# A token tower with attention and routed experts on one core: a reordered front, a value bias applied after the division, six count products

## The chip, the cores and the metric

One core of a Trainium2 chip runs the whole kernel. The time is device microseconds from launch to end, the median of three runs; the profile is one execution, with times from the start of its span. The engines are TensorE (matmuls, with PEld for its weight loads), VectorE (DVE), ScalarE (ACT), GpSimd (POOL) and SyncE (SP), which here only issues DMAs.

## The reference, cut to what matters

8 sequences of 1024 tokens go through three layers.

```
h = concat(fine_embed[x], softmax(cluster_w.T[x] + cluster_b) @ coarse_w)    # 64 + 64 columns
a = silu(_ln(_layernorm(h)))
q, k = _ln(a @ w_q + b_q, g_q, be_q) / sqrt(128), _ln(a @ w_k + b_k, g_k, be_k)
v = a @ w_v + b_v
o = softmax(q_h k_h^T) v_h              # 8 heads of 16 columns, per sequence
h = h + silu(o) @ w_o + b_o
n = _layernorm(h)
p, idx = top_k(softmax(n @ router.T), 2)         # 64 experts, capacity 128
pos = how many earlier (token, choice) pairs took the same expert
y = gelu(n @ w1.T + b1) @ w2.T + b2              # the same weights for every expert
out = h + y * sum(p where pos < 128)
```

The rows of the softmax sum to one, so a bias added to every value comes out of the attention as the same bias.

## The kernel before

The 8192 tokens are 16 chunks `u` of 512 tokens (four tiles of 128). The work has three stages.

**The front** embeds chunks 0 to 3 (two sequences) in slots `v` = 0 to 8, one after the other. Each engine walks through its own list, and in one slot it handles different steps of different chunks. For a chunk: GpSimd gathers the table's rows (L506, four DMAs) and takes roots (L523, L531); VectorE does logits, statistics and norms; ScalarE the exponentials, tanh, copies and scalings; TensorE transposes, `project_qk` and `project_v` (L868, psO in the front, psE later), and `transpose_qk`. q and k are cut into three bf16 parts: ScalarE rounds (L1199, L1204), VectorE (chunks 0, 1) or GpSimd (chunks 2, 3) subtracts. SP stores the parts to DRAM (`store_parts`, L642) and loads them back, 16 rows of each head at a time, as six pairs of terms of q and k (`first_terms`, L184 and L185, 12 DMAs for a half of the sequence), so that one bf16 product of 96 rows gives scores near fp32.

From slot 6 on come the first 48 **maxima**: `score_maximum` (L910) multiplies 128 queries with 512 keys into one of the banks psM, `find_max` (L1495) reduces it on VectorE. 16 units of this (with both halves of the keys, 32) are one set. The banks are used in turn, two of them for the first 48 units and three after; the third, psM[2], serves the front as a bank of q and k before that. A set's maxima are joined, split by GpSimd into three bf16 parts, transposed (L1516), stored by SP (`place_maxima`, L671) and, once stored, loaded as three more rows of the queries (L677), so that the scores of the loop come out with the maximum taken off.

**The loop** has 256 steps of 4 units, 32 steps for a sequence. In each unit TensorE makes a product of scores (L932, into psS), and one of maxima 12 steps ahead (L910); ScalarE takes the exponential (L1211), VectorE the maximum; once a step, TensorE multiplies the probabilities of the step before with the values (L947, into psO; a column of ones gives the sums). Chunks 4 to 15 are embedded on the side, one per 15 steps, at fixed quarters of a step (`embed_late` on each engine). `add_bias` (L124) starts a bank with a product of ones and the three bf16 parts of a bias. SP's list for the loop is written out by step: `store_out` at steps 1, 9, ..., `place_maxima` at steps 5, 13, ..., the terms of the next sequence at steps 8, 10, 22 and 25 of each 32, its values at 27; at step 236 it loads the tail's first inputs (four chunks of o_in, inv_in and h_in, L196 to L202). Engines and SP go through their lists in order: a wait holds everything behind it.

**The tail** takes the chunks in pairs: `divide` (L1611) halves the attention's output and divides it by the sums, ScalarE takes tanh (L1258), `t_silu` (L1618), `project` (L986), norm, router, choice of the experts, `count` (L1016 to L1021), `weigh`, and the feed-forward (L1030, L1286, L1043). VectorE's part of it begins with step 244, when there are no more maxima to find; TensorE and ScalarE do chunks 0 to 3 up to the router between the last scores. `count` multiplies the marks of the chosen experts with a triangle (`later`) and with ones, to count the choices ahead of each token and those of the whole chunk.

## Time and profile before

| | |
|---|---|
| three runs | 1052.67, 1052.79, 1050.95 us; median 1052.67 |
| the profiled execution | 1051.55 us; its span 1049.4 us |
| mean granted clock of TensorE | 0.977 |
| TensorE, matmuls | 987.9 us busy, 94% of the span |
| VectorE | 915.3 us, 87% |
| ScalarE | 790.9 us, 75% |
| GpSimd | 236.5 us, 23% |
| chain that ended last | TensorE 76%, VectorE 9%, issue 6%, ScalarE 3%, GpSimd 3%, DMA 2% |

Busy shares are means over the three stages; what a wait costs is read in its own stage. In a timeline a row is a run of like instructions: start, the time from the first start to the last end, engine, line, operation, result and operands, count, and in brackets the idle time of the engine before it with the work that ended that.

### The profile page before, as it was taken

The numbers are of one execution on the slowest core, as the hardware profiler recorded it, in microseconds if no ns is written. First come the engines' busy times: TensorE is split into PE (matmuls) and PEld (weight loads), VectorE is DVE, ScalarE is ACT, GpSimd is POOL, SyncE is SP. The second block draws the span as 40 slices with busy tenths as digits, with TensorE's granted clock in tenths as the row PEclk, the third lists the DMA queues.
The fourth block names the chain that finished last, engine by engine and source line by source line (L and its number), as shares of the span: only waits on it lengthen the run. The fifth ranks groups of instructions, "written<-read, shape, count | busy, mean of one in ns | idle before, by whom it ended". The sixth has DMA issues, their size and how long they took to land.

```text
span 1049.4 us, 29665 instructions
## 1 busy us (share of the span) xinstructions
PE 987.9 (94%) x11952; PEld 466.1 (44%) x11952; DVE 915.3 (87%) x2346; ACT 790.9 (75%) x1521; POOL 236.5 (23%) x365
## 2 busy tenths in 40 slices
PE   2768999999999999999999999999999798999998
PEld 1522343434343434434443434434444333778776
DVE  4769999999989999999999999989999775989874
ACT  5631889788887879888888878788887678667662
POOL 6642122223232314232232212120000011111100
PEclk9965999999999999999999999999999999999999
DMA  3274425343616162516151615152250401362101
GB/s 93 87 193 86 75 45 102 66 93 63 112 57 104 57 114 76 87 61 114 54 104 48 112 46 95 54 123 62 37 96 16 132 13 61 110 195 84 41 22 41
DMA packets 80629, 84.73 MB, mean 81 GB/s; under 512 B 22308, under 2 KB 58217, under 8 KB 80489
## 3 DMA queue, kind: packets, MB, share of 16 engines
q1 hardware_dynamic: 78444, 78.64, 33.8%
q0 software_dynamic: 2048, 4.20, 1.7%
q8 instruction: 94, 1.54, 0.7%
q14 instruction: 43, 0.35, 0.1%
HBM read 48.14 MB, written 34.60 MB: 79 GB/s over the span
## 4 chain that ended last, share of the span: by engine, by line
PE 76%; DVE 9%; issue 6%; ACT 3%; POOL 3%; DMA 2%; SPq 1%; DVEq 0%; POOLq 0%; ACTq 0%
PE psS L932 18%; PE psM L910 18%; PE psO L947 17%; PE psS L1030 5%; DVE b_neg_max L1495 5%; PE psS L1043 3%; PE psO L1043 2%; ACT prob L1211 2%; PE psE L863 2%; DMA max_rows<-mpart_t 1%; PE psE L892 1%; PE psE L124 1%; PE psM L986 1%; PE psE L879 1%; PE psE L846 1%
## 5 line engine op out<-in xcount | busy, mean ns | idle before, releaser
L1495 DVE TENSOR_REDUCE b_neg_max<-psM 128x1 f32<-128x512 f32 x1024 | 645.3, 681 | 52.9 <-PE psM L910 42.6
L1211 ACT ACTIVATE prob<-psS 128x512 f32<-128x512 f32 x1024 | 547.9, 601 | 153.4 <-PE psS L932 148.3
L910 PE MATMUL psM<-ks,qs 96*32 96x512 bf16 x4096 | 413.9, 391 | 13.8 <-DMA ks<-qk_parts 5.8
L932 PE MATMUL psS<-qs,ks 99*32 99x512 bf16 x4096 | 401.7, 382 | 13.9 <-DMA qs<-max_rows 7.8
L947 PE MATMUL psO<-prob,vs 128*17 128x512 f32 x2048 | 266.3, 594 | 1.4 <-ACT prob L1211 1.0
L910 PEld LDWEIGHTS psM<-ks,qs 96*32 96x32 bf16 x4096 | 111.4, 96 | 217.3 <-DVE b_neg_max L1495 126.7
L932 PEld LDWEIGHTS psS<-qs,ks 99*32 99x32 bf16 x4096 | 111.5, 96 | 196.5 <-ACT prob L1211 82.7
L1286 ACT ACTIVATE prob<-psS,b_sb 128x512 f32<-128x512 f32 x64 | 43.9, 687 | 44.7 <-PE psS L1030 44.7
L947 PEld LDWEIGHTS psO<-prob,vs 128*17 128x17 f32 x2048 | 54.8, 97 | 47.5 <-ACT prob L1211 9.1
L557 POOL CAST mpart<-b_both_max 128x16 bf16<-128x16 f32 x32 | 6.3, 198 | 272.5 <-DVE b_both_max L1501 272.5
L506 POOL DMA_INDIRECT a_emb<-in_table,idx_all x64 | 63.4, 990 | 18.7 <-issue 16.9
L1030 PE MATMUL psS<-y_t,w_sb 128*128 128x512 f32 x128 | 60.6, 596 | 0.0
L536 POOL TENSOR_TENSOR a_rs<-a_rs,neg_half 128x4 f32<-128x4 f32 x24 | 24.2, 1008 | 158.8 <-DVE a_rs L1466 158.8
L543 POOL TENSOR_TENSOR a_qk_rest<-a_qk_full,a_qk_part 128x512 f32<-128x512 f32 x28 | 32.0, 1159 | 102.6 <-ACT a_qk_part L1199 102.6
L618 POOL TENSOR_TENSOR c_rstd<-c_var_eps,neg_half 128x4 f32<-128x4 f32 x16 | 18.0, 1123 | 129.3 <-DVE c_var_eps L1646 129.3
L548 POOL TENSOR_TENSOR a_qk_part<-a_qk_rest,a_qk_part 128x512 bf16<-128x512 f32 x28 | 32.0, 1161 | 55.2 <-ACT a_qk_part L1204 55.2
L1043 PEld LDWEIGHTS psS<-w_sb,prob 128*128 128x128 f32 x256 | 29.9, 192 | 0.6 <-issue 0.3
L1043 PEld LDWEIGHTS psO<-w_sb,prob 128*128 128x128 f32 x256 | 29.9, 192 | 0.3
L1043 PE MATMUL psO<-w_sb,prob 128*128 128x128 f32 x256 | 29.9, 275 | 0.0
L1043 PE MATMUL psS<-w_sb,prob 128*128 128x128 f32 x256 | 29.9, 275 | 0.0
L1153 ACT ACTIVATE o_in<-a_emb,a_offset,a_rs 128x128 f32<-128x128 f32 x64 | 27.7, 494 | 2.4 <-POOL a_offset L525 2.3
L1030 PEld LDWEIGHTS psS<-y_t,w_sb 128*128 128x128 f32 x128 | 21.8, 191 | 17.0 <-issue 14.9
(170 smaller groups left out, 920.9 us busy)
## 6 DMA issues: line engine op xcount, KB each, us to landing
qk_parts<-a_qk_part SPq DMA_DIRECT2D x48, 256.0 KB, 3.3
qs<-qk_parts SPq DMA_DIRECT2D x192, 64.0 KB, 4.2
ks<-qk_parts SPq DMA_DIRECT2D x90, 128.0 KB, 4.6
o_cols<-ot SPq DMA_DIRECT2D x32, 256.0 KB, 2.1
v_rows<-a_vrow SPq DMA_DIRECT2D x16, 272.0 KB, 2.5
vs<-v_rows SPq DMA_DIRECT2D x8, 544.0 KB, 6.3
h_rows<-a_emb SPq DMA_DIRECT2D x16, 256.0 KB, 2.8
o_in<-o_cols SPq DMA_DIRECT2D x16, 256.0 KB
```

Source lines behind the costliest of these rows:

```text
L506: nc.gpsimd.indirect_dma_start(out=emb[u % EMBS][:, t, :], out_offset=None, in_=table, in_offset=bass.IndirectOffsetOnAxis(ap=c["idx_all"] ...
L543: nc.gpsimd.tensor_tensor(rest[u % 2][:, a, :], full[u % 2][:, a, :], part[0][u % STORED][:, a, :], ALU.subtract).then_inc(rest_done, 1)
L548: nc.gpsimd.tensor_tensor(part[2][u % STORED][:, a, :], rest[u % 2][:, a, :], part[1][u % STORED][:, a, :], ALU.subtract).then_inc(part2_d ...
L910: last = nc.tensor.matmul(psM[max_bank[n]][q * HP:(q + 1) * HP, :], qs[buf][0:DATA_ROWS, half, hh, at + q * HP:at + (q + 1) * HP], ks[buf] ...
L932: last = nc.tensor.matmul(psS[unit % SRING][q * HP:(q + 1) * HP, :], ks[buf][0:ROWS, GH * gb + head, tile * P + q * HP:tile * P + (q + 1) ...
L947: last = nc.tensor.matmul(psO[HP * hh:HP * hh + VW, :], vs[buf][:, tile, GH * gb + hh, :], prob[step % PRING][:, hh, :], start=tile == 0, ...
L1030: nc.tensor.matmul(psU[k % 2][:, :], c["w1"][:, k * P:(k + 1) * P], y_t[u % WAYS][:, :], start=True, stop=True).then_inc(up_done, 1)
L1043: last = nc.tensor.matmul(psD[u % 2][:, t * DIM:(t + 1) * DIM], hid[u % WAYS][:, k, t * P:(t + 1) * P], c["w2"][:, k, :], start=False, sto ...
L1153: last = nc.scalar.activation(xn[i][:, t, :], emb[u % EMBS][:, t, :], ACT.Identity, bias=offset[i][:, t:t + 1], scale=rs[i][:, t:t + 1])
L1211: nc.scalar.activation(prob[step % PRING][:, head, :], psS[unit % SRING][:, :], ACT.Exp).then_inc(score_free, 1)
L1286: nc.scalar.activation(hid[u % WAYS][:, k, :], psU[k % 2][:, :], ACT.Gelu, bias=c["b1"][:, k:k + 1]).then_inc(gelu_done, 1)
L1495: nc.vector.tensor_reduce(neg_max[e % 2][:, half_keys, unit:unit + 1], psM[max_bank[n]][:, :], AX.X, ALU.max, negate=True).then_inc(max_fr ...
```

## The change

It has five parts, all in one diff.

- The bias of the values is no longer added by TensorE in `project_v`. It is loaded as a column `v_shift`, halved once, and added by VectorE in `divide`, as a second operation that waits for the first. The bias tiles are 4 x 128 columns wide in place of 5 x 128.
- In the front, ScalarE issues half of the loads of the first terms (six of twelve, for each half of the sequence) at the end of slot 4 and in the midst of slot 6. GpSimd takes its roots ahead of its subtractions and two gathers later in each slot. TensorE transposes q and k ahead of the maxima of its slot.
- The first maxima use two banks for 16 units only, then three.
- SP issues the second turn of terms at step 14 in place of 10, then at 24 and the values at 26 in place of 25 and 27; the tail's first inputs at step 238 in place of 236, behind `place_maxima` of step 237.
- `count` makes its products with six instructions in place of eight. The total for the chunk lies in the 64 columns behind the counts.

```diff
-        c["bias_parts"] = keep("bias_parts", [BIAS_ROWS, 5 * DIM], BF16)
+        c["v_shift"] = keep("v_shift", [P, 1])
+        c["bias_parts"] = keep("bias_parts", [BIAS_ROWS, 4 * DIM], BF16)
...
-        b = n % MFIRST if n < FIRST_UNITS else n % MRING
+        b = n % MFIRST if n < MAXES else n % MRING
...
             for v in range(SLOTS_A):
+                if v + 1 < FRONT + 2:
+                    gather(v + 1, (0, 1))
+                root_back(v - 3)
+                if front(v - 1):
+                    root_front(v - 1)
                 if BY_DVE <= v - 4 < FRONT:
                     subtract_part0(v - 4, 0)
                     subtract_part0(v - 4, 1)
                 if v + 1 < FRONT + 2:
-                    gather(v + 1, (0, 1))
-                    gather(v + 1, (2,))
-                root_back(v - 3)
-                if front(v - 1):
-                    root_front(v - 1)
-                if v + 1 < FRONT + 2:
-                    gather(v + 1, (3,))
+                    gather(v + 1, (2, 3))
...
-                load_first_terms(sp, half, qk_parts, qs[0], ks[0], first_loaded[half])
+                load_first_terms(sp, half, range(0, len(Q_TERMS), 2), qk_parts, qs[0], ks[0], first_loaded[half])
...
-                    if at == 10:
+                    if at == 14:
                         next_terms(batch + 1, 0, 1)
...
-                    if at == 25:
+                    if at == 24:
                         next_terms(batch + 1, 1, 1)
-                    if at == 27:
+                    if at == 26:
                         next_values(batch + 1)
...
-                if step == LAST + 5 * SET + 4:
+                if step == LAST + 5 * SET + 6:
...
-                    add_bias(nc, c, dst[:, :], 2 * DIM, DIM)
                     for t in range(TILES):
                         last = nc.tensor.matmul(dst[:, t * DIM:(t + 1) * DIM], sx_t[u % WAYS][:, t * P:(t + 1) * P],
-                                                c["w_qkv"][:, 2 * DIM:], start=False, stop=t == TILES - 1)
+                                                c["w_qkv"][:, 2 * DIM:], start=True, stop=True)
...
-                    dst = psR[u % 2]
-                    nc.tensor.matmul(dst[:, 1, :], c["later"][:, :], marks, start=True, stop=False)
-                    for t in range(1, TILES):
-                        nc.tensor.matmul(dst[:, 1, t * EXPERTS:], c["ones"][:, :], marks[:, 0:(TILES - t) * EXPERTS],
-                                         start=False, stop=t == TILES - 1)
-                    for t in range(TILES):
-                        last = nc.tensor.matmul(dst[:, 0, 0:EXPERTS], c["ones"][:, :], marks[:, t * EXPERTS:(t + 1) * EXPERTS],
-                                                start=t == 0, stop=t == TILES - 1)
+                    ahead = psC[u % 2]
+                    nc.tensor.matmul(ahead[:, 0:TILES * EXPERTS], c["later"][:, :], marks, start=True, stop=False)
+                    nc.tensor.matmul(ahead[:, TILES * EXPERTS:], c["ones"][:, :], marks[:, (TILES - 1) * EXPERTS:], start=False, stop=False)
+                    nc.tensor.matmul(ahead[:, EXPERTS:TILES * EXPERTS], c["ones"][:, :], marks[:, 0:(TILES - 1) * EXPERTS],
+                                     start=False, stop=False)
+                    for t in range(2, TILES + 1):
+                        last = nc.tensor.matmul(ahead[:, t * EXPERTS:], c["ones"][:, :], marks[:, 0:(TILES + 1 - t) * EXPERTS],
+                                                start=False, stop=t == TILES)
...
             for v in range(SLOTS_A):
                 if v and front(v):
                     transpose_exp(v)
-                maxima_first(v, 0)
                 if front(v - 3):
                     transpose_qk(v - 3, 0)
                     transpose_qk(v - 3, 1)
                 if v and front(v):
                     coarse(v)
+                maxima_first(v, 0)
...
+            def first_terms(half):
+                act.wait_ge(parts_stored[half], 16 * PARTS)
+                load_first_terms(act, half, range(1, len(Q_TERMS), 2), qk_parts, qs[0], ks[0], first_loaded[half])
...
                     round_rest(v - 4, 1)
+                if v == 6:
+                    first_terms(1)
...
                     round_full(v - 3, 1)
+                if v == 4:
+                    first_terms(0)
...
-                    nc.vector.scalar_tensor_tensor(out=half_o[u % 2][:, :], in0=o_in[w][:, :], scalar=0.5, in1=inv_in[w][:, :],
-                                                   op0=ALU.mult, op1=ALU.mult).then_inc(o_done, 1)
+                    nc.vector.scalar_tensor_tensor(out=o_in[w][:, :], in0=o_in[w][:, :], scalar=0.5, in1=inv_in[w][:, :],
+                                                   op0=ALU.mult, op1=ALU.mult).then_inc(o_divided, 1)
+                    dve.wait_ge(o_divided, u + 1)
+                    nc.vector.tensor_scalar(half_o[u % 2][:, :], o_in[w][:, :], c["v_shift"][:, 0:1], None, ALU.add).then_inc(o_done, 1)
```

## Rows read from the trace of the kernel before

**Rows 1.** The page's slices, 40 of 26.2 us: TensorE's busy tenths and granted clock.
```profile
PE   2768999999999999999999999999999798999998
...
PEclk9965999999999999999999999999999999999999
```

**Rows 2.** Timeline of VectorE, the weights at the start.
```profile
6.32 0.42 DVE L1366 TENSOR_REDUCE w_mean<-w_qkv 128x2 f32<-128x256 f32 x1 [4.98 <-DMA bias<-in_b]
...
11.30 1.01 DVE L1389 COPY bias_parts<-bias_part 1x640 bf16<-1x640 bf16 x3
```

**Rows 3.** Timeline of SP's queue, first and last of the twelve first loads.
```profile
55.00 0.34 SPq L184 DMA_DIRECT2D qs<-qk_parts  x1
...
60.06 0.43 SPq L185 DMA_DIRECT2D ks<-qk_parts  x1
```

**Rows 4.** Timeline of GpSimd, the subtraction of chunk 2.
```profile
60.08 2.26 POOL L543 TENSOR_TENSOR a_qk_rest<-a_qk_full,a_qk_part 128x512 f32<-128x512 f32 x2 [8.47 <-ACT a_qk_part L1199]
```

**Rows 5.** Timeline of VectorE from 57 to 94 us.
```profile
57.66 1.29 DVE L1489 TENSOR_TENSOR a_qk_part<-a_qk_rest,a_qk_part 128x512 bf16<-128x512 f32 x2 [0.47 <-ACT a_qk_part L1204]
63.97 0.69 DVE L1473 TENSOR_TENSOR a_qk<-psS,a_rs 128x512 f32<-128x512 f32 x1 [5.02 <-POOL a_rs L531]
...
65.17 5.53 DVE L1495 TENSOR_REDUCE b_neg_max<-psM 128x1 f32<-128x512 f32 x8
72.46 17.18 DVE L1495 TENSOR_REDUCE b_neg_max<-psM 128x1 f32<-128x512 f32 x25 [1.76 <-PE psM L910]
...
93.81 0.23 DVE L1516 STREAM_TRANSPOSE mpart_t<-mpart 128x64 bf16<-128x64 bf16 x1
```

**Rows 6.** Timeline of TensorE from 63 to 100 us.
```profile
63.15 1.05 PE L910 MATMUL psM<-ks,qs 96*32 96x512 bf16 x8 [5.80 <-DMA ks<-qk_parts]
...
69.89 1.12 PE L892 MATMUL psS<-ident,a_qk 128*128 128x128 f32 x4
...
99.32 0.64 PE L932 MATMUL psS<-qs,ks 99*32 99x512 bf16 x4
```

**Rows 7.** Timeline of ScalarE, copy_v of chunk 3.
```profile
56.51 0.60 ACT L1180 ACTIVATE a_vrow<-psO 128x512 f32<-128x512 f32 x1 [4.06 <-PE psO L879]
```

**Rows 8.** Timeline of VectorE in the loop, four maxima without idle time.
```profile
803.66 2.48 DVE L1495 TENSOR_REDUCE b_neg_max<-psM 128x1 f32<-128x512 f32 x4
```

**Rows 9.** Timeline of TensorE in the loop, one of twelve value bias products.
```profile
150.42 0.39 PE L124 MATMUL psE<-bias_parts,ones 65*128 65x512 bf16 x1
150.65 1.06 PE L879 MATMUL psE<-w_qkv,h_in 128*128 128x128 f32 x8
```

**Rows 10.** Timeline of SP's queue: first tail load, store and loads of maxima.
```profile
816.19 0.66 SPq L196 DMA_DIRECT2D o_in<-o_cols  x1
...
827.31 0.33 SPq L671 DMA_DIRECT2D max_rows<-mpart_t  x1
837.11 1.87 SPq L677 DMA_DIRECT2D qs<-max_rows  x3
```

**Rows 11.** Timeline of TensorE around its idle time at 834 us.
```profile
832.15 1.04 PE L947 MATMUL psO<-prob,vs 128*17 128x512 f32 x8
...
840.41 0.62 PE L932 MATMUL psS<-qs,ks 99*32 99x512 bf16 x4 [6.35 <-DMA qs<-max_rows]
...
842.09 1.88 PE L947 MATMUL psO<-prob,vs 128*17 128x512 f32 x8
```

**Rows 12.** Timeline of VectorE in the tail.
```profile
855.25 1.25 DVE L1611 SCALAR_TENSOR_TENSOR half_o<-o_in,inv_in 128x512 f32<-128x512 f32 x2
...
890.35 0.29 DVE L1684 TENSOR_SCALAR chosen<-marked 128x256 bf16<-128x256 f32 x1
...
913.60 0.42 DVE L1692 TENSOR_TENSOR before<-psM,carry 128x256 f32<-128x256 f32 x1 [0.32 <-PE psM L1021]
```

**Rows 13.** Window of one tail pair: busy PE, PEld, DVE, ACT, POOL; clock; DMA.
```profile
913.01:933.09 20.08, 20.08 (x142) 15.92 (x140) 18.23 (x84) 14.10 (x25) 2.79 (x4) 1.00 0.64 188
```

**Rows 14.** Timeline of TensorE, start of the tail.
```profile
892.91 0.63 PE L996 MATMUL psM<-ident,y 128*128 128x128 f32 x4 [1.24 <-DVE y L1732]
```

More of the change, by code:

```diff
@@ L101, in build @@
         c["w_qkv"] = keep("w_qkv", [P, 3 * DIM])
-        c["bias"] = keep("bias", [BIAS_ROWS, 5 * DIM])
-        c["bias_parts"] = keep("bias_parts", [BIAS_ROWS, 5 * DIM], BF16)
+        c["bias"] = keep("bias", [BIAS_ROWS, 4 * DIM])
+        c["v_shift"] = keep("v_shift", [P, 1])
+        c["bias_parts"] = keep("bias_parts", [BIAS_ROWS, 4 * DIM], BF16)
         c["cluster_b"] = keep("cluster_b_sb", [P, CLUSTERS])
@@ L172, in load_terms, with load_first_terms @@
         sp.dma_start(ks[r, heads, :], part(1, K_TERMS[i])).then_inc(loaded, 16)
-def load_first_terms(sp, half, qk_parts, qs, ks, loaded):
+def load_first_terms(engine, half, terms, qk_parts, qs, ks, loaded):
     at = slice(half * BANK, (half + 1) * BANK)
@@ L180, in part @@
         return qk_parts[0, a, n].rearrange("(h d) n -> d h n", d=HD)[:, 0:GH, at]
-    for i in range(len(Q_TERMS)):
+    for i in terms:
         r = slice(i * HD, (i + 1) * HD)
-        sp.dma_start(qs[r, half, 0:GH, :], part(0, Q_TERMS[i])).then_inc(loaded, 16)
-        sp.dma_start(ks[r, 0:GH, at], part(1, K_TERMS[i])).then_inc(loaded, 16)
+        engine.dma_start(qs[r, half, 0:GH, :], part(0, Q_TERMS[i])).then_inc(loaded, 16)
+        engine.dma_start(ks[r, 0:GH, at], part(1, K_TERMS[i])).then_inc(loaded, 16)
 def load_values(sp, batch, v_rows, vs, v_loaded):
@@ L279, in run @@
     bias_mean = setting_up.enter_context(nc.sbuf_tensor("bias_mean", [BIAS_ROWS, 2], F32))
-    bias_rest = setting_up.enter_context(nc.sbuf_tensor("bias_rest", [BIAS_ROWS, 5 * DIM], F32))
-    bias_part = [setting_up.enter_context(nc.sbuf_tensor(f"bias_part{n}", [BIAS_ROWS, 5 * DIM], BF16)) for n in range(PARTS)]
+    bias_rest = setting_up.enter_context(nc.sbuf_tensor("bias_rest", [BIAS_ROWS, 4 * DIM], F32))
+    bias_part = [setting_up.enter_context(nc.sbuf_tensor(f"bias_part{n}", [BIAS_ROWS, 4 * DIM], BF16)) for n in range(PARTS)]
     setting_up.close()
@@ L342, in run @@
     psR = [r[:, :].rearrange("p (j n) -> p j n", j=2) for r in (psM[2], psE)]
+    psC = [r[:, BANK - (TILES + 1) * EXPERTS:] for r in (psM[2], psE)]
     max_bank, max_before = max_banks()
@@ L412, in run @@
     o_loaded, h_loaded = inputs["o_loaded"], inputs["h_loaded"]
+    o_divided = late("o_divided")
     o_done = late("o_done")
@@ L1392, in weights @@
                 nc.vector.tensor_scalar(c["shift"][:, 0:1], c["shift"][:, 0:1], QSCALE, None, ALU.mult).then_inc(gain_scaled, 1)
+                nc.vector.tensor_scalar(c["v_shift"][:, :], c["v_shift"][:, :], 0.5, None, ALU.mult).then_inc(v_shift_halved, 1)
             def logits(u):
@@ L1589, in _ @@
             dve.wait_ge(v_copied, FRONT)
+            dve.wait_ge(v_shift_halved, 1)
             nc.vector.memset(psO[:, :], 0.0).then_inc(out_cleared, 1)
```

14 lines of the change are left out of this document (7 added, 7 removed).

## The prediction

> **What bounds the kernel now.** I read the page's slices first, then the timeline of each engine where the diff touches it. In the slices [rows 1] the reader is to see three stages. Up to about 100 us TensorE is far from full and its granted clock falls to 0.6 and 0.5 in the third and fourth slice: the front, with the embedding of four chunks and the first 48 maxima. From there TensorE stands at 9 in almost every slice: the loop. The end is full on TensorE again: the window of one pair of the tail gives TensorE 20.08 us of 20.08 and VectorE 18.23 [rows 13]. So in the loop and in the tail a microsecond of TensorE counts and VectorE has little room; in the front a wait counts. One hole stands in the loop: TensorE idles 6.35 us until 840.41, for rows of maxima [rows 11].
>
> **The start.** VectorE begins with the weights when the seventh load of its group lands, at 6.32 [rows 2]. The change takes one load out of that group; loads leave SP's queue 0.46 us apart (the pitch of the later ones [rows 3]), so some 0.4 us. The bias tiles shrink from 640 to 512 columns in six kinds of operation, which fill most of the 6 us from there to the end of the last, the three copies, at 12.31 [rows 2]. A fifth of their columns, less what an operation costs however short it is, I estimate at 0.7 us, from 0.3 to 0.9; a third tiny scaling may cost 0.1 back. Together 1.0 us earlier, from 0.6 to 1.3. VectorE has no idle time between there and its first logits, so the whole front starts that much earlier. The value bias product that goes from the front adds a little on TensorE; I leave it inside the range.
>
> **The front.** In the old order, two things hold the first maxima. SP issues its twelve loads of the first terms from 55.00 to 60.49 one by one, and TensorE starts on them at 63.15 [rows 3, 6]. And VectorE's last two norm_back wait until 63.97 for GpSimd's root, which stands behind the subtraction of chunk 2, 60.08 to 62.30 [rows 4, 5]; VectorE's first maxima are queued behind them, so they start at 65.17. After eight of them TensorE does eight transposes (69.89 on, 1.97 us in all), and VectorE idles 1.76 us [rows 5, 6].
>
> In the new order GpSimd takes the root of chunk 3 ahead of that subtraction, some 5 us earlier, and this wait is gone. What is late next is VectorE's own subtraction for chunk 1 (57.66 to 58.95 [rows 5]), which waits for ScalarE. ScalarE now waits for the stored parts (SP's first load at 55.00 shows when they land; 54.0 in the new order) and issues six loads. The trace has no load issued by ScalarE; the nearest row is SP's issue, 0.43 us, 0.46 apart [rows 3]: 2.8 us, to 56.8. Behind them on ScalarE stand copy_v of chunk 3 (56.51 now, after 4.06 us of idle time that hide most of this [rows 7]), round_rest and the scalings, and behind those VectorE's subtraction. So that step stays about where it is, at 58.95 to 59.1. Then norm_back of chunk 3 (1.29 us), transposes (1.97) and the first product (0.6): VectorE's first maximum at 63.0, where it was at 65.17. The loads land at 59.8 or so and are not what is waited for. For an issue at nothing VectorE starts at 61.5; for one of 1.1 us, as long as one of GpSimd's subtractions (2.26 for two [rows 4]), which is far off, at 67.
>
> Now the 48 maxima. With two banks one takes 0.69 us (17.18 for 25 [rows 5]); unhampered, as in the loop, 0.60 (2.48 for four, less the overlap of 0.08 [rows 8]). The change gives three banks from the 17th on: 16 x 0.695 + 32 x 0.60 = 30.3 us and 0.3 us of small operations, against 35.1 from 65.17 to 100.3, since the hole of 1.76 us goes too. The end comes at 93.6. The rows of maxima have their own chain: transpose at 93.81, scores at 99.32, 5.5 us [rows 5, 6]. In the new order the transpose comes after 39 maxima at 88.0, so the scores can start at 93.5 too. The loop starts 99.32 - 93.4 = **5.9 us earlier**, from 2 (dear issues) to 8 (free ones). The second half's loads, needed at 74, land near 70.
>
> **The loop.** Twelve value bias products go. One stands from 150.42 to 150.65 with TensorE busy on both sides [rows 9], 0.23 us; 12 x 0.23 = **2.8 us**. If VectorE took the place of TensorE just there, half of it.
>
> **The hole.** SP issues twelve loads of 256 KB for the tail from 816.19 [rows 10]. The rows of maxima go out behind them at 827.31, and the next step, which needs them stored, is issued at 837.11 only; TensorE gets them at 840.41 after 6.35 us of idle time [rows 10, 11]. Slower products follow: the four groups from 840.41 to 842.09 take 1.68 us, and the eight on the values 1.88 us after it; before the hole the same eight take 1.04. So the lower level costs another 0.84 us on the values and about as much on the four, for they show 0.62 us where 512 columns in bf16 show 0.39 at the full clock [rows 9]. Together 6.35 + 1.7 = 8.1 us. The change puts these loads two steps later, which on SP is behind this store of maxima: they begin when its loads are out, at about 830.7 on the old scale. The hole goes: **8.1 us**, at least 6.3. What the loads then meet is the last store of maxima; see the rivals. The other moves on SP (the second turn of terms from step 10 to 14 and so on) put loads behind stores of maxima as well and I cost them at nothing: the terms are needed at step 20, six steps of some 3 us later, against 9 issues of 0.46 and a few us of landing.
>
> **The tail.** Each of 16 divides gets a second operation on VectorE with a wait for the first. The first stays as it is: 1.25 us for two [rows 12]. For the added one the trace has a tensor_scalar of 256 columns at 0.29 us and the scalar_tensor_tensor of 512 at about 0.65 [rows 12]. By the first, doubled in columns only, 0.43 us, and with 0.1 for the wait that breaks the overlap 0.5 each; by the second 0.75. I take 0.5, as the nearer row is the same operation. Where it lies on the path: at 855.25 ScalarE waits for the first two divides, and the scores for ScalarE: 0.9 us. The third and fourth have room. The fifth and sixth stand ahead of the choices and of the y for which TensorE idles 1.24 us until 892.91 [rows 14]: 0.9 us more. Then two more fall into one pair where VectorE idles only 0.32 us at 913.60 [rows 12]: some 0.4 us. After that a pair has 20.08 - 18.23 = 1.85 us of idle VectorE [rows 13] for 1.0 of new work: hidden. Sum **2.2 us** of loss, and 4.2 at 0.75 each.
>
> The Trainium skill's page "VectorE: DVE Perf Modes", section "The perf-mode tier table (the rule you actually need)", lets fp32 tensor_scalar in SBUF run at two elements a cycle, and two-tensor operations at one. The row agrees for an immediate scalar (256 columns in 0.29 us, where the two-tensor addition of 256 at 913.60 takes 0.42 [rows 12]); none here shows 512 columns with a scalar per partition. By the page the loss stays at 2.2 us; at one element a cycle it would be the 4.2.
>
> The count products fall from eight to six with 896 columns before and after (by the diff), so only what a product costs beside its columns can go: 0.23 us for 512 columns [rows 9] leaves 0.02 at 2.4 GHz, 32 x 0.02 = 0.6 us at most; I put 0.3.
>
> **Sum.** -5.9 - 2.8 - 8.1 + 2.2 - 0.3 = **-14.9 us**. The profiled execution took 1051.55 us (span 1049.4 and 2.15 around it), which is 1.1 below the median 1052.67 and inside the three runs. So 1036.7 from it and 1037.8 from the median; I say **1037.0**.
>
> **Rivals.**
> (a) ScalarE's issues are dear. Against: SP's are 0.43. At 1.1 us the first maxima come at 67 and the front gives 2 us in place of 5.9: 1041.
> (b) The hole moves to the last set. The tail's loads took 20.9 us in all (816.19 to 837.1 [rows 10]); put at 830.7 they end at 851.6, and the last store of maxima, issued just ahead of the first divides (855.25 [rows 12], 847.1 without the hole), waits behind them. From that store's end TensorE got its rows 3.3 us later (837.11 to 840.41), so at 855 here, and it wants them eight steps of some 2.6 us and TensorE's own later work after the hole, near 857. For: only 2 us of room. With the loads 5 us slower a hole of 3 us: 1040.
> (c) VectorE becomes the bound in the tail (0.75 us or more for the new operation, which uses up 1.5 of 1.85 us a pair): 1039 to 1041.
> (d) The change doesn't do what it says: SP's queue still has the loads ahead of the rows, the hole stays. Against: the order in the diff. 1045.
> (e) Slower than before. The clock stays low into the loop. It is 0.5 at the end of the front [rows 1] and TensorE's first products of the loop take 0.64 us at 99.32 [rows 6]; a step of eight such groups and the values (1.04 us [rows 11]) then costs some 2.6 us more. Six such steps beyond those of now eat the 15 us; ten end near 1063 (1037 + 26). Against: TensorE is as dense at the start of the new loop as it was, and by the slices it came back soon after [rows 1].
>
> **How the numbers follow.** The forecast with its own spread 0.6 (1034 to 1040); (a) 0.1; (b) 0.11; (c) 0.09; (d) 0.05; (e) 0.03; 0.02 for small moves that cancel. The range goes from 1033 (free issues, cheap operation) to 1043, which leaves out (d), (e) and the worst sums. A difference of 0.2% (2 us) is about what a measurement of this kernel can tell. Faster 0.94, same 0.02, slower 0.04.
>
> **What would show it.** First maximum on VectorE near 63 and then 0.60 us apart from the 17th; first scores near 93.4; no idle time of TensorE above 1 us for maxima after 800; L879 right behind the maxima's products; the added operation at 0.42 to 0.5 us; PE still full in each pair of the tail. I am wrong if the maxima start after 65, if a hole opens ten steps later, or if VectorE is full in the pairs of the tail.

## The result, and the profile after

| | before | after |
|---|---|---|
| median | 1051.81 us (4 runs) | 1043.9 us (4 runs, 1042.87 to 1046.01) |
| ratio, 95% interval | | 0.9923 [0.9911, 0.9935] |
| the profiled execution, its span | 1051.55, 1049.4 | 1042.87, 1041.0 |
| mean granted clock of TensorE | 0.977 | 0.976 |

The change makes the kernel 8.1 us faster, where 14.9 had been worked out; 1043.9 lies just above the range. Line numbers of the kernel after are 1 to 13 higher than before (maxima L911, scores L933, values L948, project_v L880, find_max L1505, divide L1622 and L1625, residual L1639, tanh L1263, exponential L1216).

First the page's slices of the kernel after, TensorE's busy tenths and granted clock, beside [rows 1]: the same three stages, and the 7 of before in slice 32 (the hole) is a 9.

```profile
PE   2779999999999999999999999999999988999998
...
PEclk9965999999999999999999999999999999999999
```

To see where the time went, one event was compared that stands in both traces once for each set of 8 steps: the transpose of its maxima on VectorE (L1516 before, L1526 after), 32 of them. The lead of the kernel after, that is by how much earlier the event comes, is 5.67 us at the first, 3.87 at the second, 5.22 at that of step 188, 4.24 at the next, 4.11 at the last before the hole, 12.31 at the last of all (step 244), and 8.4 at the end. So there are two gains (front, hole), one slow gain (the loop) and three losses: in the first steps, ahead of step 192, and from step 244 on. Each is shown below.

The front: timeline of VectorE in the kernel after, to be held against [rows 5].

```profile
62.27 11.21 DVE L1505 TENSOR_REDUCE b_neg_max<-psM 128x1 f32<-128x512 f32 x16 [2.63 <-PE psM L911]
74.30 10.26 DVE L1505 TENSOR_REDUCE b_neg_max<-psM 128x1 f32<-128x512 f32 x17 [0.81 <-PE psM L911]
...
88.14 0.23 DVE L1526 STREAM_TRANSPOSE mpart_t<-mpart 128x64 bf16<-128x64 bf16 x1
```

The first maximum comes at 62.27 (65.17 before; 63.0 was forecast), 16 units take 11.21 us (0.70 each, two banks) and the 17 behind them 10.26 (0.60, three banks), and the transpose stands at 88.14 (88.0 was forecast). TensorE in the same kernel, beside [rows 6]:

```profile
94.29 0.62 PE L933 MATMUL psS<-qs,ks 99*32 99x512 bf16 x4 [1.67 <-DMA qs<-max_rows]
...
99.36 1.61 PE L948 MATMUL psO<-prob,vs 128*17 128x512 f32 x8
100.79 0.40 PE L933 MATMUL psS<-qs,ks 99*32 99x512 bf16 x4
```

The scores follow 6.15 us after that transpose, not 5.5, and TensorE has nothing else to do for 1.67 us. Then its products stay at the slow level (granted clock 0.50, the lower of TensorE's two levels, 1.2 and 2.4 GHz) to about 100.5, 6.2 us after the first scores; before, it was to 103.1, 3.8 us after them.

The loop: TensorE in the kernel after, one of twelve project_v, beside [rows 9].

```profile
146.25 0.39 PE L911 MATMUL psM<-ks,qs 96*32 96x512 bf16 x4
146.57 1.16 PE L880 MATMUL psE<-w_qkv,h_in 128*128 128x128 f32 x8
147.66 0.40 PE L933 MATMUL psS<-qs,ks 99*32 99x512 bf16 x4
```

From the start of the bias product to the scores behind it 1.21 us passed before (150.42 to 151.63); now it is 1.09 from the start of L880. The product of 0.23 us is gone and 0.12 of it is won. The weight loads (PEld) of the same place, before and after:

```profile
150.42 1.09 PEld L879 LDWEIGHTS psE<-w_qkv,h_in 128*128 128x128 f32 x8
```

```profile
146.57 0.97 PEld L880 LDWEIGHTS psE<-w_qkv,h_in 128*128 128x128 f32 x8 [0.43 <-DVE a_qk L1483]
```

Before, the eight loads began together with the bias product and took 1.09 us; now they begin with their own first product and take 0.97. So it is the loads' row that shrank by 0.12, and the rest of the bias product (0.11 of its 0.23 us) had run while the loads behind it were under way.

Ahead of step 192: SP's queue in the kernel after, then TensorE's wait there, first in the kernel before, then in the kernel after.

```profile
694.83 2.48 SPq L644 DMA_DIRECT2D qk_parts<-a_qk_part  x3
697.41 0.41 SPq L673 DMA_DIRECT2D max_rows<-mpart_t  x1
699.89 1.82 SPq L679 DMA_DIRECT2D qs<-max_rows  x3
```

```profile
707.33 0.40 PE L932 MATMUL psS<-qs,ks 99*32 99x512 bf16 x4 [1.23 <-DMA qs<-max_rows]
```

```profile
703.09 0.40 PE L933 MATMUL psS<-qs,ks 99*32 99x512 bf16 x4 [2.21 <-DMA qs<-max_rows]
```

The maxima's store stands behind three stores of parts of chunk 15, before and after. The wait of 1.23 us is now one of 2.21.

The hole: SP's queue in the kernel after, beside [rows 10].

```profile
823.21 0.33 SPq L673 DMA_DIRECT2D max_rows<-mpart_t  x1
826.16 1.82 SPq L679 DMA_DIRECT2D qs<-max_rows  x3
828.35 0.66 SPq L196 DMA_DIRECT2D o_in<-o_cols  x1
...
843.05 0.32 SPq L673 DMA_DIRECT2D max_rows<-mpart_t  x1
848.78 1.87 SPq L679 DMA_DIRECT2D qs<-max_rows  x3
```

The store goes out ahead of the tail's loads, and TensorE's 6.35 us of idle time [rows 11] and the slow products behind them are gone: the lead grows by 8.2 us in this set. The last store of maxima now waits 5.7 us for its landing behind the loads (843.05 to 848.78, 1.45 before); TensorE has no wait for it.

The tail: VectorE at step 244 in the kernel after, beside the first row of [rows 12]; then TensorE there, first in the kernel before, then in the kernel after.

```profile
842.95 0.65 DVE L1622 SCALAR_TENSOR_TENSOR o_in<-o_in,inv_in 128x512 f32<-128x512 f32 x1
843.63 0.49 DVE L1625 TENSOR_SCALAR half_o<-o_in,v_shift 128x512 f32<-128x512 f32 x1
844.03 0.69 DVE L1622 SCALAR_TENSOR_TENSOR o_in<-o_in,inv_in 128x512 f32<-128x512 f32 x1
```

```profile
857.70 0.40 PE L932 MATMUL psS<-qs,ks 99*32 99x512 bf16 x4 [0.64 <-ACT prob L1211]
...
859.69 1.03 PE L947 MATMUL psO<-prob,vs 128*17 128x512 f32 x8
```

```profile
846.44 0.40 PE L933 MATMUL psS<-qs,ks 99*32 99x512 bf16 x4 [1.67 <-ACT prob L1216]
...
847.99 1.04 PE L933 MATMUL psS<-qs,ks 99*32 99x512 bf16 x8
848.81 1.92 PE L948 MATMUL psO<-prob,vs 128*17 128x512 f32 x8
```

A divide now takes 1.08 us from start to start (about 0.6 before). ScalarE waits for it with two tanh, and TensorE for ScalarE: 1.67 us, where it was 0.64. After it the eight products on the values take 1.92 us in place of 1.03: the slow level again (granted clock 0.51, shown below), in a stretch where nothing had been expected.

### The profile page after: what moved, and what is told of

Read it like the earlier page. It is cut to its first block, busy times and chain, and to the rows that moved or that the text cites. A ratio compares the mean times of both kernels' runs of the same rounds, so it can differ in the third digit from the quotient of the medians.

```text
span 1041.0 us, 29587 instructions
## 1 busy us (share of the span) xinstructions
PE 986.8 (95%) x11904; PEld 463.9 (45%) x11904; DVE 919.7 (88%) x2363; ACT 790.4 (76%) x1521; POOL 236.2 (23%) x365
## 4 chain that ended last, share of the span: by engine, by line
PE 74%; DVE 11%; issue 6%; ACT 3%; POOL 2%; DMA 2%; SPq 1%; ACTq 0%; DVEq 0%; POOLq 0%
PE psS L933 19%; PE psM L911 18%; PE psO L948 17%; DVE b_neg_max L1505 5%; PE psS L1031 5%; PE psS L1044 2%; PE psO L1044 2%; PE psE L865 2%; ACT prob L1216 2%; PE psE L893 1%; PE psE L880 1%; DMA max_rows<-mpart_t 1%; PE psM L987 1%; DMA qs<-max_rows 1%; PE psE L848 1%
## 5 line engine op out<-in xcount | busy, mean ns | idle before, releaser
L1505 DVE TENSOR_REDUCE b_neg_max<-psM 128x1 f32<-128x512 f32 x1024 | 642.9, 681 | 48.4 <-PE psM L911 39.4
L1216 ACT ACTIVATE prob<-psS 128x512 f32<-128x512 f32 x1024 | 547.8, 601 | 150.0 <-PE psS L933 144.1
L911 PE MATMUL psM<-ks,qs 96*32 96x512 bf16 x4096 | 414.2, 393 | 4.1 <-DVE b_neg_max L1505 3.4
L933 PE MATMUL psS<-qs,ks 99*32 99x512 bf16 x4096 | 402.5, 383 | 11.3 <-ACT prob L1216 7.1
L948 PE MATMUL psO<-prob,vs 128*17 128x512 f32 x2048 | 267.0, 595 | 1.4 <-ACT prob L1216 1.0
L911 PEld LDWEIGHTS psM<-ks,qs 96*32 96x32 bf16 x4096 | 111.7, 97 | 205.9 <-DVE b_neg_max L1505 121.0
L933 PEld LDWEIGHTS psS<-qs,ks 99*32 99x32 bf16 x4096 | 111.6, 96 | 196.5 <-ACT prob L1216 85.4
L948 PEld LDWEIGHTS psO<-prob,vs 128*17 128x17 f32 x2048 | 54.7, 97 | 48.2 <-ACT prob L1216 9.6
```

What stands on the lines that cost most here:

```text
L911: last = nc.tensor.matmul(psM[max_bank[n]][q * HP:(q + 1) * HP, :], qs[buf][0:DATA_ROWS, half, hh, at + q * HP:at + (q + 1) * HP], ks[buf] ...
L933: last = nc.tensor.matmul(psS[unit % SRING][q * HP:(q + 1) * HP, :], ks[buf][0:ROWS, GH * gb + head, tile * P + q * HP:tile * P + (q + 1) ...
L948: last = nc.tensor.matmul(psO[HP * hh:HP * hh + VW, :], vs[buf][:, tile, GH * gb + hh, :], prob[step % PRING][:, hh, :], start=tile == 0, ...
L1216: nc.scalar.activation(prob[step % PRING][:, head, :], psS[unit % SRING][:, :], ACT.Exp).then_inc(score_free, 1)
L1505: nc.vector.tensor_reduce(neg_max[e % 2][:, half_keys, unit:unit + 1], psM[max_bank[n]][:, :], AX.X, ALU.max, negate=True).then_inc(max_fr ...
```

## Experiments

Ratios are against runs of the kernel before on the same chip; a microsecond figure is the ratio's distance from 1, times 1052.4. Where two changed kernels are compared, the difference of their ratios and that of their medians are given; "the change" then stands for 0.9923 and 1043.9.

| kernel | median, us | ratio [95%] |
|---|---|---|
| hole_alone | 1045.11 | 0.9928 [0.9915, 0.9942] |
| front_alone | 1047.58 | 0.9959 [0.9945, 0.9973] |
| vbias_alone | 1054.32 | 1.0021 [1.001, 1.0031] |
| vbias_back | 1040.59 | 0.9885 [0.987, 0.99] |
| no_added_op | 1040.16 | 0.9892 [0.9877, 0.9907] |
| loads_on_sp | 1043.85 | 0.9928 [0.9914, 0.9941] |
| turn_early | 1042.62 | 0.9919 [0.9906, 0.9933] |
| maxima_ahead | 1040.62 | 0.9893 [0.9878, 0.9908] |
| after_again (the change itself) | 1044.05 | 0.9925 [0.9911, 0.9938] |
| bias_in_tail | 1039.84 | 0.9885 [0.987, 0.9899] |
| tanh_split | 1035.77 | 0.9847 [0.9834, 0.9859] |
| bias_in_loop | 1037.55 | 0.9858 [0.9843, 0.9872] |

The theory at the outset: hole and front do what was said; the value bias (the product taken out of `project_v`, the operation added to `divide`) costs more than it gives, because the waits that it lengthens are followed by slow products. The rival: these are waits alone, and slow products come at random or from other parts. (The expectations call the wait ahead of step 192 that of step 196; it is the same one.)

### The parts one by one

**hole_alone**, the kernel before with one number changed:

```diff
-                if step == LAST + 5 * SET + 4:
+                if step == LAST + 5 * SET + 6:
```

> The kernel before with one number changed: the tail's first loads go out at step 238 of the loop in place of 236, behind the maxima's store. Theory (the hole is worth what the trace shows, 6.35 us of idle TensorE and the slow products behind it): 8.2 us faster than before, 1043.6, and TensorE waits nowhere above 1.5 us for rows of maxima after 800. Rival (the loads now stand ahead of the last set's store and take part of it back as a new wait): 5 us faster or less, and the trace shows TensorE idle for rows of maxima at the last set.

Measured: 7.6 us faster [6.1 to 8.9]. TensorE waits nowhere for rows of maxima after 800, so the rival falls. The hole of before is not always 6.35 us: it was 4.18 in the trace of front_alone and 5.03 in that of vbias_alone. This trace tells one more thing. Its front is that of the kernel before, instruction for instruction, and yet it is 0.46 us later at the first transpose and 1.62 at the second: executions differ by so much in the front and the first steps, and no loss there that is smaller can be read from one trace.

**front_alone**, the kernel before with the front's edits only:

```diff
-        b = n % MFIRST if n < FIRST_UNITS else n % MRING
+        b = n % MFIRST if n < MAXES else n % MRING
...
+                if v == 4:
+                    first_terms(0)
```

> The kernel before with the reordered front alone (half of the first loads on ScalarE, GpSimd's roots first, transposes ahead of the maxima, three banks from the 17th maximum). Theory A (what the front gains is 4.1 us at the first scores, 5.0 less the 0.9 that comes from the smaller bias tiles, and 1.2 of it is lost again because TensorE's products stay at the slow level longer at the start of the loop): 3 us faster than before, 1048.8; 2 us if the longer wait before step 196 comes with it. Theory B (the loop's start is no slower for the front, the loss came with the missing bias products): 4.1 us faster, 1047.7. The prediction's own terms for these edits, 5.9 less 1.0, gave 4.9 faster.

Measured: 4.3 us faster [2.8 to 5.8]. Theories A and B and the prediction's 4.9 all lie inside; the front gives about what was said of it, and the run does not tell A from B. The wait ahead of step 192 is 1.46 us here, so it does not come with the front.

**vbias_alone**, the kernel before with the value bias moved and nothing else:

```diff
-                    add_bias(nc, c, dst[:, :], 2 * DIM, DIM)
...
+                    dve.wait_ge(o_divided, u + 1)
+                    nc.vector.tensor_scalar(half_o[u % 2][:, :], o_in[w][:, :], c["v_shift"][:, 0:1], None, ALU.add).then_inc(o_done, 1)
```

> The kernel before with the value bias moved to the tail alone (column, smaller bias tiles, no bias product in project_v, the added operation in divide). The prediction's terms: -1.0 at the start, -2.8 in the loop, +2.2 in the tail, so 1.6 us faster. Theory from the trace of the changed kernel: -0.9 at the start, -1.35 in the loop (0.11 us for each of twelve products, as the first weight load that the bias product covered now shows), +3.9 in the tail (1.0 of waiting at step 244, 1.7 of slow products behind it, 1.2 later): 1.7 us slower, 1053.5. If the slow products at step 244 come from another part of the change, it is within 0.3 us of before.

Measured: 2.2 us slower [1.1 to 3.3]. By the prediction's terms it should have been 1.6 faster; this is the part that failed. The three parts add up to -9.7 us, the whole measured -7.9 to -8.1, which their intervals allow. The other moved loads of SP and the six counts are in none of the three.

**vbias_back**, the changed kernel with that part undone.

```diff
+                    add_bias(nc, c, dst[:, :], 2 * DIM, DIM)
...
-                    nc.vector.tensor_scalar(half_o[u % 2][:, :], o_in[w][:, :], c["v_shift"][:, 0:1], None, ALU.add).then_inc(o_done, 1)
```

> The changed kernel with the value bias put back into project_v (and the divide as it was); all else stays. Theory from the trace: 1.7 us faster than the changed kernel, so about 1042.2, some 9.6 faster than before; at step 244 TensorE has no idle time above 0.7 us and no slow products behind it. By the prediction's terms it would be 1.6 us slower than the changed kernel, 1045.5.

Measured: 1040.59, 12.1 us faster than before and 3.3 (medians) to 4 us (ratios) faster than the change. From this side too, the value bias is a loss, and twice the 1.7 us that was expected, since that sum had nothing for the wait ahead of step 192. Hole and front alone add up to 11.9 us, so the other moved loads and the six counts, which this kernel has too, are worth nothing that can be seen. Its trace has one wait of 0.63 us at step 244 and no slow products there, and ahead of step 192 it waits 1.32 us. Its timeline of SP, to be held against the three rows of the kernel after above:

```profile
697.16 1.77 SPq L642 DMA_DIRECT2D qk_parts<-a_qk_part  x3
699.04 0.45 SPq L671 DMA_DIRECT2D max_rows<-mpart_t  x1
701.21 1.82 SPq L677 DMA_DIRECT2D qs<-max_rows  x3
```

From the first store of parts to the loads of the maxima it is 4.05 us here and 5.06 there. All kernels in which the maxima stand behind the parts fall on one of these two sides, by the value bias alone:

| | with the bias product (before, hole_alone, front_alone, vbias_back) | without (after, after_again, vbias_alone, no_added_op, loads_on_sp, turn_early) |
|---|---|---|
| parts' first store to maxima's loads | 4.05 to 4.31 us | 4.99 to 5.79 us |
| TensorE's wait ahead of step 192 | 1.23 to 1.46 us | 2.14 to 2.99 us |
| lead lost in that set | 0 to 0.23 us | 0.92 to 3.32 us |
| a packet of 16 KB on the queue `q8 instruction` starts, from the parts' first store | 0.10 to 0.24 us ahead of it | 0.85 to 1.81 us behind it |

Where more is lost than the wait itself, the granted clock is 0.50 behind it. SP's order is the same on both sides; what differs is the last row. Beside the program's own transfers the profile lists a DMA queue named `q8 instruction`, which in these traces moves one packet of 16 KB about every 9 us in the loop. Here is the DMA view of the 6 us from the first store of parts (GB/s in 40 slices; the queue's packets, MB and share), first of the kernel after, then of vbias_back, where the packet has started 0.24 us earlier and so is not counted:

```profile
GB/s 0 0 0 0 0 27 382 314 287 362 341 314 321 341 321 314 96 14 20 27 307 341 328 382 312 198 38 27 20 21 6 0 0 0 0 0 0 0 0 0
...
q8 instruction: 1, 0.02, 1.4%
```

```profile
GB/s 0 0 0 0 0 7 314 314 328 348 321 157 307 341 307 382 348 335 341 369 355 305 159 15 0 0 0 0 0 0 0 0 0 0 0 9 16 2 1 1
```

In the kernel after the packet runs from 0.91 to 2.24 us, and then the stores move 96 GB/s and less for 0.6 us, where it is above 300 in vbias_back. In four of the six traces without the bias product it starts within 1 us of the first store, and the longer it takes (1.31, 1.33, 1.62, 1.83 us), the later the second store lands (3.99, 4.09, 4.44, 4.78 us); in the other two it starts later and the third store is late. So the stores are held up by this packet, as far as ten traces can tell; no run moves the packet by itself, and that it comes later because 16 bias products are gone from TensorE's list is not shown.

### The costs one by one

**no_added_op**: the changed kernel, divide as before and no product either, so that the value bias is left out and the output is not that of the reference.

```diff
-                    nc.vector.tensor_scalar(half_o[u % 2][:, :], o_in[w][:, :], c["v_shift"][:, 0:1], None, ALU.add).then_inc(o_done, 1)
```

> The changed kernel without the added operation of the tail: divide writes half_o directly, as before; the value bias is left out of the computation altogether. It separates the price of the added operation from what the missing bias products give. Theory (the operation costs 1.0 us of waiting at step 244, 1.2 us later in the tail, and in some executions another 1.7 us of slow products): 2.2 to 3.9 us faster than the changed kernel, 1040.0 to 1041.7. The prediction's terms: 2.2 faster, 1041.7. Rival (the loss in the tail has another cause, the moved loads or the longer wait of SP): less than 1 us faster, and TensorE still idles more than 1 us at step 244.

Measured: 1040.16, 3.3 us (ratios) to 3.7 us (medians) faster than the change. TensorE's wait at step 244 is 0.64 us, so the rival falls. From step 244 to the end the five traces without the added operation (hole_alone, front_alone, vbias_back, no_added_op, bias_in_loop) gain or lose at most 0.1 us against the kernel before. That holds with eight count products (the first two) and with six, so taking two out is worth nothing that can be seen.

**after_again**, the changed kernel once more.

> The changed kernel itself, beside the three below on the same chip, as their point of reference: 1043.9 again, within 1 us. Theory (its idle times of 1.67, 2.2 and 1.68 us for rows of maxima and for ScalarE are there in each execution, the slow products behind them not in each): the two waits at step 196 and step 244 are there again; behind them products of scores of 0.62 or 0.66 us in one or both places.

Measured: 1044.05. Both waits are there (2.14 and 1.67 us), but the products are at full speed behind both, where slow ones had been expected behind one at least. Windows of the profile behind the second: length, busy PE, PEld, DVE, ACT and POOL, granted clock, DMA share, GB/s; first the kernel after, then this run.

```profile
848.00:850.00 2.00, 2.00 (x17) 0.60 (x20) 1.93 (x5) 1.08 (x2) 0.00 (x0) 0.51 0.02 6
```

```profile
848.00:850.00 2.00, 2.00 (x28) 0.75 (x26) 1.86 (x4) 1.28 (x3) 0.00 (x0) 1.00 0.00 0
```

The same instructions, the same wait, and a clock of 0.51 or 1.00. From step 244 to the end this trace loses 2.3 us, the first 3.9. So the added operation costs 2.3 us, and what was lost beyond that is clock. Held against vbias_back, product by product, the 2.3 us are 1.0 at step 244, 0.8 around the wait for y (0.42 of it that wait, the rest just ahead of it) and 0.4 some 24 us later. In the seven traces with the wait of 1.67 or 1.68 us, slow products stand behind it in five.

**loads_on_sp**: the changed kernel, ScalarE's loads given back to SP.

```diff
-                load_first_terms(sp, half, range(0, len(Q_TERMS), 2), qk_parts, qs[0], ks[0], first_loaded[half])
+                load_first_terms(sp, half, range(len(Q_TERMS)), qk_parts, qs[0], ks[0], first_loaded[half])
...
-                if v == 4:
-                    first_terms(0)
```

> The changed kernel with all twelve loads of the first terms on SP again and none on ScalarE. Theory (the first maxima wait for the transposes of chunk 3, and ScalarE's 2.8 us of issues only hold copy_v and what follows): within 1 us of the changed kernel, 1043 to 1045; the last load is issued near 58.6 and lands near 61.2, while the transposes end at 61.6. Rival (the halved issue time is what brings the first maxima forward): TensorE waits for the loads, its first product comes 1.5 us or more later, 1045.5 or more.

Measured: 1043.85, no change. TensorE's first product of maxima, in its timeline:

```profile
61.68 1.04 PE L911 MATMUL psM<-ks,qs 96*32 96x512 bf16 x8 [1.72 <-DMA ks<-qk_parts]
```

It stands at 61.60 in the kernel after. With ScalarE free the transposes are done early and the loads are waited for; with ScalarE issuing it is the other way round, and both end at the same moment. The Trainium skill's page "Perfetto Trace Analysis", section "DMA Optimizations", says that spreading DMAs over the engines that can issue them may help where the making of descriptors is the bottleneck. Here it gained nothing: the six issues taken from SP, 0.45 us each on ScalarE, hold up ScalarE's own chain by as much.

**turn_early** and **maxima_ahead**, two repairs of the changed kernel, one edit each:

```diff
-TURN_AFTER = 38
+TURN_AFTER = 34
```

> The changed kernel with the first set's transpose after 35 maxima in place of 39. Theory A (in the changed kernel the first scores wait 1.67 us for their rows of maxima, TensorE having nothing else to do): the wait goes and the loop starts 1.6 us earlier, 1042.3. Theory B (the idle time is also what brings the slow products in the first 6 us of the loop): the slow level ends earlier as well, 2.8 us faster, 1041.1. Rival (the maxima themselves end the front): no change within 0.5 us.

```diff
-                embed_late(step)
                 if step % SET == SET - LEAD % SET + 1 and step + LEAD <= STEPS + 1:
                     place_maxima((step + LEAD) // SET - 1)
+                embed_late(step)
```

> The changed kernel with one swap in SP's list for the loop: in each step the maxima's store and loads come ahead of the stores of the parts of q and k. Theory (before step 196 the maxima stand behind three stores of parts of chunk 15, and TensorE idles 1.23 us before and 2.21 after the change for its rows): that wait goes, 1.2 to 2.2 us faster than the changed kernel, 1041.7 to 1042.7. Rival (the wait is the landing of the loads, not their place): no change.

turn_early: 1042.62; its gain over the change, 0.4 us by the ratios and 1.3 by the medians, is within the uncertainty. In its trace the wait is 0.38 us in place of 1.67 and full speed is back at about 97.0 (100.5 there); the lead at the second transpose is 6.23 in place of 3.87, more than the wait alone, as theory B says. One trace would not carry that, but of the traces with the front's edits and without the bias product, the three with this edit (with bias_in_tail and tanh_split below) have a lead of 6.0 to 6.8 there, the five without it 2.9 to 4.8. The same execution lost 2.86 us ahead of step 192.

```profile
93.01 0.62 PE L933 MATMUL psS<-qs,ks 99*32 99x512 bf16 x4 [0.38 <-DMA qs<-max_rows]
...
97.56 1.04 PE L948 MATMUL psO<-prob,vs 128*17 128x512 f32 x8
```

maxima_ahead: 1040.62, 3.2 to 3.3 us faster than the change, above the 1.2 to 2.2 that the wait alone would give. There is no wait for maxima ahead of step 192; SP's queue there:

```profile
693.23 0.32 SPq L673 DMA_DIRECT2D max_rows<-mpart_t  x1
694.66 2.14 SPq L679 DMA_DIRECT2D qs<-max_rows  x3
696.85 1.64 SPq L644 DMA_DIRECT2D qk_parts<-a_qk_part  x3
```

The lead doesn't fall there but grows by 1.4 us, since the wait of 1.23 that the kernel before has is gone too.

### Waits or clock

**bias_in_tail**: both repairs together on the changed kernel (the two edits above).

> The changed kernel with both repairs: the first set's transpose after 35 maxima, and the maxima ahead of the parts in SP's list; the value bias stays in the tail. Theory: the 3.3 us of the second repair and about 1.3 of the first add up, 1039.3; the wait of 1.68 us at step 244 stays, with slow products behind it. Rival (the repairs take away the same loss): 1040.6, as the better of the two alone.

Measured: 1039.84, 0.8 us faster than maxima_ahead alone. That lies between the theory (1039.3) and the rival (1040.6), and the intervals allow both. In its trace the lead is 17.27 us at step 244, and 5.1 of it are lost from there on: slow products behind the wait of 1.68 us, and again near 880 behind a wait for y (1.66 us, 1.24 in [rows 14]).

**tanh_split**: the same, and one tanh a step later.

```diff
                 if step == 52:
                     t_tanh(0)
+                if step == 53:
                     t_tanh(1)
```

> The same as the one before, and ScalarE takes tanh of chunk 1 one step later (step 245, behind four more exponentials), so that only one divide with its added operation is waited for at step 244. Theory A (the wait alone costs): 1.0 us faster than the one before, 1038.3. Theory B (the slow products go with the wait): 2.0 to 2.7 faster, 1036.6 to 1037.3. Rival (the wait moves to the projection of chunk 1 a step later): no change, 1039.3.

Measured: 1035.77, some 4 us faster than bias_in_tail, more than either theory, and 16.1 faster than before (ratio 0.9847): the fastest of all. The two traces differ by 3.5 us: 2.7 of them come from step 244 on, as theory B says, the other 0.8 were there before, and executions differ by as much in the front. TensorE at step 244, first in bias_in_tail, then here:

```profile
841.47 0.51 PE L933 MATMUL psS<-qs,ks 99*32 99x512 bf16 x4 [1.68 <-ACT prob L1216]
841.91 0.61 PE L125 MATMUL psM<-bias_parts,ones 65*128 65x512 bf16 x1
842.31 1.91 PE L987 MATMUL psM<-w_o_sb,so 128*128 128x128 f32 x8
```

```profile
839.56 0.40 PE L933 MATMUL psS<-qs,ks 99*32 99x512 bf16 x4 [0.55 <-ACT prob L1216]
...
844.19 0.39 PE L125 MATMUL psM<-bias_parts,ones 65*128 65x512 bf16 x1 [1.05 <-DVE h L1640]
```

This tells wait from clock. The idle time has not gone: it is 0.55 and 1.05 us in two places in place of 1.68 in one. What has gone are the slow products, here and near 880: the granted clock is 1.00 from the first steps of the loop to the last slices of the tail, and the loss from step 244 on is 2.4 us, not 5.1. The clocks of all runs agree: the mean granted clock is 0.978 to 0.980 in all five runs here and 0.975 to 0.977 in all four of bias_in_tail. Why the clock held behind the wait for y, which is still 1.66 us, this run doesn't say.

**bias_in_loop**: both repairs with the value bias back in project_v.

> Both repairs with the value bias put back into project_v and the divide as before. Theory (the bias products cost 1.4 us in the loop and 0.9 at the start, the added operation 2.2 and more in the tail): 1037.5, faster than the one with the bias in the tail by 1 to 2.5 us, and no slow products at steps 196 and 244. Rival (the moved bias is worth having once the waits that it meets are repaired, as the prediction's terms say, 1.6 us): 1.6 us slower than the one with the bias in the tail.

Measured: 1037.55, 2.8 us faster than bias_in_tail by the ratios, with no slow products at either place. It is slower than tanh_split by 1.2 (by the ratios) to 1.8 us, which is about what the prediction's terms gave for the moved bias, 1.6. But that comparison doesn't settle it: tanh_split also has its tanh a step later, this kernel hasn't, and the two intervals overlap. The value bias back in `project_v` and the tanh split, both at once, were not run.

## Why the prediction missed

| term | forecast | trace of the change | what the runs show |
|---|---|---|---|
| start and front | -5.9 | -5.0 at the first scores, -3.9 at the second transpose | front_alone, without the start, -4.3 (of it forecast -4.9) |
| loop, twelve products | -2.8 | -1.35 | |
| wait ahead of step 192 | 0 | +1.0 | 0.9 to 3.3 in six traces; maxima_ahead, which takes it out, 3.2 to 3.3 faster |
| hole | -8.1 | -8.2 | hole_alone -7.6 |
| tail | +2.2 | +3.9 | 2.3 to 2.4 without slow products, 3.6 to 5.2 with them |
| six counts | -0.3 | | nothing seen |
| sum | -14.9 | -8.4 | -7.9 to -8.1 |

**The start and the front.** VectorE's first logits came 0.88 us earlier (1.0 was forecast), its first maximum at 62.27 for 63.0, three banks gave 0.60 us a unit, a load issued by ScalarE took 0.45. Between the two and three banks VectorE idled 0.81 us, which was not in the sum. VectorE's last maximum of the 48 ended at 93.74, where 93.6 was forecast. What missed was the chain of their rows: it took 6.15 us from the transpose to the first scores, not 5.5, and TensorE's last product of maxima had ended 1.67 us before them. That is no chance of one execution: in the seven traces with the new front that wait here for 1.6 us or more it takes 6.1 to 7.3 us, in the three with the old front 5.5; what lengthens it was not separated. The slow level then lasted longer than in the trace of before; as hole_alone shows, that much differs between executions.

**The loop's bias product** was mis-sized: "One stands from 150.42 to 150.65 with TensorE busy on both sides" is right, but 12 x 0.23 took for granted that what follows it moves up by as much. The weight loads of the eight products ran under it, as their rows above show, and they still take 0.97 of their 1.09 us without it. One product is worth 0.12 us, by the lead over the loop 0.11.

**What was missed altogether** is the wait ahead of step 192, 1.23 us before and 2.1 to 3.0 after. It was in the trace of before, on the very queue that the prediction reads for the hole, but of waits for maxima the prediction named only those after 800. Taking the bias product out lengthens it; by the ten traces above a packet of `q8 instruction` then falls among the stores, which no run tested by itself. Behind the longer wait four of the six traces show slow products.

**The hole** came out as worked out. Rival (b) was right that the last store would wait (5.7 us) and wrong that TensorE would want its rows before they came.

**The tail.** The added operation takes 0.49 us, its successor starts 0.40 after it, and the first two divides cost TensorE 1.03 us more of waiting for ScalarE (0.9 was forecast), the stretch around the wait for y 0.8 (0.9), a later wait 0.4 (0.4); all in all 2.3 without slow products, for 2.2. The Trainium skill's "VectorE: DVE Perf Modes", section "The perf-mode tier table (the rule you actually need)", has fp32 `tensor_scalar` in SBUF at twice the rate of `tensor_tensor`. The rows agree in the order but show less of it: one source with a scalar per partition at 0.49 us, two sources at 0.65 to 0.69 for the same 512 columns. What failed is the step from a wait to its price. I took a lengthened wait at its length, though [rows 11] show two slow groups behind the idle time of the hole, and the prediction itself priced them at 1.7 us there. Rival (e) had the mechanism, but only at the start of the loop and only as a large loss. None of the prediction's three signs of being wrong came: the maxima start at 62.27, no hole opens, VectorE is not full in the pairs of the tail. They looked at where the terms of the sum might fail, not at waits elsewhere or at the clock behind a wait.

All in all, front and loop gave 3.5 us less in the trace, the wait ahead of step 192 took 1.0, the tail took 1.7 more than forecast, the counts gave 0.3 less and the hole 0.1 more: 6.4 of the 6.5 us that are missing.

## What to carry to other kernels

Price an added wait of TensorE at its length and, as the upper bound, at the slow products that may stand behind it: here a wait of 1.7 us cost 1.0 or 2.7, by execution, and splitting it into two shorter ones gave 2.7 us by the traces, more than its whole length. An instruction taken out of a dense stream gives back only what its neighbour doesn't need: look at what ran under it. And before a hole is repaired in one place, list all waits of the same kind in the whole run, as the next one may be the cheaper gain: a swap of two calls in SP's list gave 3.2 us.

## What the runs showed that was not expected

- The same instructions behind the same idle time of 1.67 us ran at a granted clock of 0.51 in one execution of the change and of 1.00 in another. In the eight traces of kernels that keep the added operation the tail cost 2.3 or 2.4 us where no slow products came in it, 3.6 to 3.9 with one stretch of them, 5.1 or 5.2 with more.
- Taking the bias products out made the stores ahead of step 192 land 0.7 to 1.7 us later, in six traces against four. In the six a packet of the queue `q8 instruction` starts among these stores, in the four just ahead of them.
- In the front, half of the loads on ScalarE or all on SP came out at the same first product to within 0.1 us (61.60 and 61.68), since each order delays the other input by as much.
